# TensorE's loop placed directly behind the code ahead of it, with no fixed fetch-block slot for its head

**Profile.** How to read it: one execution, slowest core, us unless ns; L and a number is a source line. 1 busy time by engine, 2 the same in 40 slices (tenths; PEclk the granted TensorE clock), 3 DMA queues, 4 the chain that set the end, 5 groups by cost and what they waited for, 6 DMA issues and landing times.

```text
span 353.5 us, 21206 instructions
## 1 busy us (share of the span) xinstructions
PE 323.5 (91%) x9062; PEld 210.6 (60%) x9062; DVE 256.1 (72%) x1267; ACT 173.3 (49%) x279; POOL 180.2 (51%) x206
## 2 busy tenths in 40 slices
PE   4785889699999999999999999999999999999963
PEld 3643555466666667656766666666666666666541
DVE  6889357467777787787777777777778777777861
ACT  1353234355555555555555555555555555555511
POOL 2618176345556665555776555556665553333310
PEclk9999699999999999999999999999999999999995
DMA  6565567975976977979789799797697697874000
GB/s 208 205 149 196 189 175 257 268 223 118 308 220 178 335 208 215 310 200 258 226 212 302 182 269 265 179 326 240 156 344 197 198 310 220 235 258 130 5 2 1
DMA packets 51125, 74.94 MB, mean 212 GB/s; under 512 B 36356, under 2 KB 38804, under 8 KB 51092
## 3 DMA queue, kind: packets, MB, share of 16 engines
q1 hardware_dynamic: 50228, 74.10, 71.6%
q10 hardware_dynamic: 864, 0.47, 0.5%
HBM read 66.30 MB, written 2.24 MB: 194 GB/s over the span
## 4 chain that ended last, share of the span: by engine, by line
PE 88%; DVE 4%; issue 4%; DMA 1%; ACT 1%; SPq 0%; ACTq 0%; DVEq 0%
PE x L786 17%; PE x L760 14%; PE x L807 12%; PE x L777 12%; PE sc L822 12%; PE sc L816 5%; PE x L770 5%; PE x L753 4%; PE x L798 3%; DVE junk L616 1%; DVE Mc L497 1%; PE x L848 1%; DVE H L608 1%; DMA k<-in_params 1%; PE sc L725 1%
## 5 line engine op out<-in xcount | busy, mean ns | idle before, releaser
L702 POOL TENSOR_TENSOR Hm<-H,M 128x800 f32<-128x800 f32 x64 | 110.7, 1729 | 144.1 <-issue 79.1
L411 ACT ACTIVATE G<-x 128x800 f32<-128x800 f32 x128 | 107.3, 839 | 123.3 <-PE x L760 116.9
L616 DVE CUSTOM_DVE_ANT_0 junk<-sc,X 128x200 f32<-128x200 f32 x512 | 151.6, 362 | 17.3 <-PE sc L822 17.3
L608 DVE SCALAR_TENSOR_TENSOR H<-x,ratio,G 128x400 f32<-128x400 f32 x128 | 75.2, 629 | 68.0 <-ACT G L421 68.0
L786 PE MATMUL x<-X,W 64*32 64x200 f32 x2048 | 81.0, 351 | 8.5 <-issue 4.9
L786 PEld LDWEIGHTS x<-X,W 64*32 64x32 f32 x2048 | 46.6, 142 | 51.0 <-issue 48.1
L421 ACT ACTIVATE G<-x 128x400 f32<-128x400 f32 x128 | 57.5, 501 | 30.2 <-PE x L807 30.2
L807 PE MATMUL x<-G,BD 64*32 64x400 f32 x1024 | 64.0, 503 | 1.3 <-issue 1.3
L760 PE MATMUL x<-X,W 64*32 64x200 f32 x2048 | 63.4, 342 | 1.1 <-issue 1.1
L777 PE MATMUL x<-X,W 64*64 64x200 f32 x1024 | 54.9, 332 | 0.0
L822 PE MATMUL sc<-Hm,W3s 32*64 32x400 f32 x1024 | 54.6, 494 | 0.0
(11 more groups left out here) (104 smaller groups left out, 130.1 us busy)
## 6 DMA issues: line engine op xcount, KB each, us to landing
X<-in_tokens_t SPq DMA_DIRECT2D x64, 800.0 KB, 6.9
M<-mask_rows SPq DMA_DIRECT2D x30, 400.0 KB, 6.4
W<-Wc SPq DMA_DIRECT2D x160, 36.0 KB
mask_rows<-Mc SPq DMA_DIRECT2D x2, 800.0 KB, 5.9
cb<-bias_parts SPq DMA_DIRECT2D x42, 4.5 KB
cb<-bias_parts SPq DMA_DIRECT2D x40, 9.0 KB
bias_parts<-C3a SPq DMA_DIRECT2D x2, 192.0 KB, 2.5
big<-in_cbig ACTq DMA_DIRECT2D x1, 333.5 KB, 3.0
```

The costliest lines, as they stand in the source:

```text
L411: nc.scalar.activation(G1[:, s % 2, a].rearrange("p (n m) -> p n m", n=2), x1[:, :, 0:W2C], ACT.Silu).then_inc(silu1_done, 1)
L608: nc.vector.scalar_tensor_tensor(out=H2[:, t % 2, half], in0=x2[:, b, 0:W2C], scalar=ratio[:, A_2:A_2 + 1], in1=G2[:, t % 2, half], op0=AL ...
L616: last = nc.vector.tensor_tensor_reduce(out=junk[:, u], in0=sc[:, 2 * c + a, b * L:b * L + L], in1=X[:, t % RX, u * L:u * L + L], scale=1. ...
L702: nc.gpsimd.tensor_tensor(Hm[:, t % 2], H2[:, t % 2], M2[:, t // TM % RM, t % TM], ALU.mult).then_inc(hm_done, 1)
```

**Timings so far.**

- time, median of 3 runs: 356.62 us (356.11 to 357.5)
- the profiled execution: its own time / its span: 355.34 us / 353.5 us
- TensorE (PE) busy: 323.5 us, 91% of the span
- VectorE (DVE) busy: 256.1 us, 72%
- GpSimd (POOL) busy: 180.2 us, 51%
- ScalarE (ACT) busy: 173.3 us, 49%
- mean granted TensorE clock: 0.979 of full
- chain that ended last: PE 88%, DVE 4%, issue 4%
- bytes moved by DMA: 74.94 MB, mean 212 GB/s

**Task.**

```python
def dice(x, alpha):
    p = sigmoid(x)
    return p * x + (1.0 - p) * alpha * x

def din_attention(target, seq, length, p):       # seq: (2048, 200, 16)
    t = jnp.broadcast_to(target[:, None, :], seq.shape)
    inp = jnp.concatenate([t, seq, t - seq, t * seq], axis=-1)
    h = dice(inp @ p['aW1'] + p['ab1'], p['aal1'])      # 64 -> 16
    h = dice(h @ p['aW2'] + p['ab2'], p['aal2'])        # 16 -> 8
    score = (h @ p['aW3'] + p['ab3'])[..., 0]
    mask = jnp.arange(L)[None, :] < length[:, None]
    score = jnp.where(mask, score, 0.0)
    return jnp.einsum('bl,bld->bd', score, seq)

pool1 = din_attention(target1_emb, seq1_emb, seq1_len, p)
pool2 = din_attention(target2_emb, seq2_emb, seq2_len, p)
emb = jnp.concatenate([user_emb, pool1, target1_emb, pool2, target2_emb], axis=1)
return mlp(emb, p)                                # 80 -> 32 -> 16 -> 1, sigmoid
```

**Patch.** TensorE's loop is emitted with no `head_slot`. Its first instruction follows the last one of the third slot, wherever that falls in a block, and there is no branch over the rest of a block. The body, its number of turns and the other engines' programs stay as they are.

```diff
             turns = (NT - TW) // TURN
             for s in range(TW):
                 slot(s)
-            with nc.Fori(0, turns, engines=[mybir.EngineType.PE], head_slot={mybir.EngineType.PE: 0}) as turn:
+            with nc.Fori(0, turns, engines=[mybir.EngineType.PE]) as turn:
                 for s in range(TW, TW + TURN):
                     slot(s, turn)
             for s in range(TW + TURN * turns, NT + 2):
                 slot(s)
```

**Forecast.** TensorE, busy 91% of the span, was taken to set the end. Nine back edges refetching whole turns gave about 475 us, only the head's block about 419 us; somewhat quicker later fetches put the likeliest at 455 us, range 400 to 490.

**After the run.** Run time went down by 0.58%.

The changed kernel takes 354.50 us (median of 16 runs, 353.54 to 356.72) against 356.60 us for the one before (16 runs, 354.94 to 359.29). The ratio is 0.9942, 95% interval 0.9919 to 0.9966: 2.1 us, or 0.6%, faster. The profiled execution took 353.93 us at a span of 352.1 us, 1.4 us less than before.

What follows compares the result with a forecast made beforehand.

Steps and rivals of the forecast that it cites:

- the loop's code would no longer be held from turn to turn: At TensorE's nine back edges: the loop's head is gone and code is fetched again, likeliest 455 us in all.
- the head lies roughly mid-block: At TensorE's loop head: read from fetch times ahead of the loop; the body then touches eight blocks, fetching ahead wants a ninth.
- a body that touches eight blocks loses its code at back edges: At the loop's back edges: fetching ahead wants a ninth block, nothing shows nine are held; about 419 to 475 us.
- a lost turn costs 13.5 us, and all nine back edges lose it: In later turns: each pays the first turn's price, 4.90 + 36.87 - 28.29 = 13.5 us; nine times that is 121 us.
- 475 us for the full loss: Kernel time if all nine back edges run a turn on fetched code: 121 us added, less the entry's gain.
- 2 to 5 us gained at the entry: At the loop's head: without the branch TensorE goes straight on, next block fetched behind useful work; 2 to 5 us, once.
- the strongest way to the other side: At the back edges: body still touches seven blocks, or nine are held; only entry's gain left, about 353 us; faster 0.16.

**Why the prediction was wrong.**

**What happened.** The loop's code is held from turn to turn as before, since from its new place, slot 16 of a block (16 instructions behind the start of one; not a slot of work), the body still touches seven blocks: 12 transfers of code in the whole run, where there were 13, and 28.27 us for a later turn, where it took 28.29. What the change removed is one stop. Before, the program branched at the loop's head into a block of code not fetched yet, and TensorE stood for 4.90 us. Now it goes straight on within the block it is in, and the gap is 0.31 us. A kernel that keeps a branch but lands in the same block (head at slot 48) also has a gap of only 0.30 us. So the stop was the fetch, not the branch.

**What the measured 2.1 us are.** They are what is left of that stop at the end of the loop's first turn. The size comes from timed runs: 354.50 us for 356.60, and, with the weights, biases and tokens of tiles 6 to 8 sent earlier in both, 354.4 for 356.5. The profiles show it less well. From the third slot's end to the second turn the changed kernel took 41.05 us for 41.77, with the earlier loads 41.17 for 43.47. With the head at slot 48 and at slot 60 the stop is gone as well and 12 blocks are fetched, but the times were only 0.6 and 0.7 us below the kernel before, with intervals that take in no change. How much of the stop's removal reaches the end there is open.

**Forecast: 455 us, since the loop's code would no longer be held from turn to turn.** This was wrong for this kernel, and the step that failed is the place of the head. The prediction read from the times of the fetches ahead of the loop that the head lies roughly mid-block. It lies at slot 16: the stalls of the first turn come 1,264 and 1,520 instructions behind the head, where they came after 1,280 and 1,536 with the head at slot 0. From slot 16 the 1,729 instructions reach into seven blocks only, and every turn but the first runs on held code as before. The reading was too coarse for what hung on it. In the kernel before a transfer shows on the queue up to 4.6 us after the block ahead of it is entered (74.1 for 69.58 us), by an estimate from 4.67 us for 288 instructions some 280 instructions, and the answer turned on whether the head came before or after slot 63.

**Forecast: a body that touches eight blocks loses its code at back edges.** The mechanism was right, and the runs show its threshold between slots 60 and 72, where the count of blocks puts it (after slot 63). With the head at slot 60 (seven blocks) the kernel took 356.2 us with 12 transfers of code. At slot 72 (eight) it took 424.3 us with 48, and at slot 100 it took 430.7 us with 57. The kernel before fetched eight blocks between 31 and 76 us and none for 250 us after, and past the threshold each lost turn fetches nine. From this I take it that eight are held: seven that the body touches and the one fetched ahead. On this the Trainium skill, page "Runtime: NRT & Kernel Launch", section "Instruction fetch mechanics", gives TensorE 128 KiB or 2,048 instructions, refilled in blocks of 256. The traces agree: that is the eight blocks. The same section of the Trainium skill calls the cost of crossing a block boundary "mostly hidden". That doesn't hold in this loop's first turn, where single boundaries cost 0.45 and 1.83 us in the changed kernel and up to 3.55 us with the early loads and the head at slot 0. In the changed kernel's later turns, on held code, TensorE has no wait of 0.15 us or more at a boundary.

**Forecast: a lost turn costs 13.5 us, and all nine back edges lose it.** The size was near: the nine lost turns measured with the head at slots 100 and 72 cost 11.9 to 17.5 us more than 28.2, on average 15.2 us. The count was not: five of nine were lost there, four at slot 72. The estimate of 475 us for the full loss would have been too high even there, where the runs took 417.7 to 446.1 us.

**Forecast: 2 to 5 us gained at the entry.** 2.1 us came, within the range but not by the way forecast, which had the next block fetched behind useful work and nothing taken back later. The gap and the slower slot behind it (granted clock 0.65) had cost 4.90 + (6.98 - 4.67) = 7.2 us, and at slot 6 TensorE was that much further ahead: 8.3 us, less the 1.1 us by which its third slot had ended earlier. Some 5 us were then given back, and the forecast had no term for that. First TensorE waited 6.24 us for biases whose load stands behind a wait for the stored masks. This wait isn't the only limit. With these loads sent ahead of the masks' wait, the wait for the biases was gone and the time still 354.4 us, as stalls of 2.60, 1.31 and 2.66 us stood at block boundaries instead. The same early loads with the head at slot 0 took 356.5 us, so the change is worth 2.1 us with and without the bias wait. That the first turn ends when its last block has come is read from the traces; no run made the fetches faster, so that last step is argued and not shown.

**Named as the strongest way to the other side: the body still touches seven blocks, 353 us.** This is what happened, at 354.5 us. The prediction had given faster a chance of 0.16.

**What to carry to other kernels.**

This loop, which runs on held code, has a cliff: from the head's slot plus the body's length one counts the blocks touched, and one block too many costs whole turns (here 68 us between slots 60 and 72), while on the safe side the slot is worth a microsecond or two. With a head left where it falls, 47 more instructions ahead of this loop would take it from slot 16 to slot 63, by the count the last that is safe; so either count them, or ask for a slot a little beyond where the code ahead ends, in the same block (slot 48 lost nothing at a back edge, 355.4 us). Where a forecast turns on such a threshold, find the place by counting instructions to the stalls at block boundaries, not from the times of transfers.

**What the runs showed of the hardware that was not expected.**

- Past the threshold not every back edge loses the code. With the head at slot 100 turns 3, 5, 6, 7 and 9 of ten began with a gap, by their gaps of 6.14, 6.84, 4.62, 4.12 and 7.12 us; at slot 72 four did. The turn behind a lost one ran on held code three times in five there, and four times in four at slot 72. What decides it was not found. It would account for the jumps of the kernel's time from run to run, 417.7 to 446.1 us, though only one of these runs was profiled.
- A lost turn fetches everything again, nine transfers, not only the block of the head. One lost back edge so costs 11.9 to 17.5 us and not one gap.
- In the first turn a block of 256 instructions is worth about 4.2 us of work (4.67 us for 288), and its fetch can take longer: in the kernel before, the block that begins 768 instructions behind the head could be used at 52.10 us, an estimated 5.6 us after the one ahead of it was entered (that was at the eighth matmul of L777 in slot 4, by the count), with the DMA engines 79% busy through that turn.
